# Expert stage of a graph-attention and mixture-of-experts layer: tiles of 384 rows in place of 512

## What was changed

`TILE` goes from 512 to 384. The number of 128-row chunks in a tile, `CH`, goes from 4 to 3, the tiles per list, `NT1`, from 38 to 49, and all tiles, `NT`, from 76 to 98. The buffers and PSUM tiles of the stage are shaped by `TILE` and shrink with it. The number of steps `KT` that the plan compares the counts with is now rounded up, from 32 to 43.

```diff
-TILE = 512
+TILE = 384
 CH = TILE // P
...
-    ROWS = 2 * TOKENS
     NL = E - 1
     NT1 = (TOKENS + NL * (TILE - 1)) // TILE
     NT = 2 * NT1
     CAP = TOKENS + TILE
+    KT = -(-TOKENS // TILE)
...
-    assert N == P and D == P and G % OCT == 0 and H % P == 0 and ROWS % TILE == 0 and NO % TOKR == 0
+    assert N == P and D == P and G % OCT == 0 and H % P == 0 and NO % TOKR == 0
...
-        kth = keep_to_route("kth", [P, TOKENS // TILE])
+        kth = keep_to_route("kth", [P, KT])
...
-            KT = TOKENS // TILE
...
-                    nc.gpsimd.iota(kth[:], pattern=[[TILE, TOKENS // TILE]], base=0, channel_multiplier=0,
+                    nc.gpsimd.iota(kth[:], pattern=[[TILE, KT]], base=0, channel_multiplier=0,
```

## The program it belongs to

```python
x = x + gnn(layernorm(x), adj, W, a)            # per graph, softmax over the neighbours
xt = x.reshape(16384, 128); xn = layernorm(xt)
top_p, top_idx = top_k(softmax(xn @ Wr + br), 2)
weights = top_p / top_p.sum(-1, keepdims=True)
xe = xn[None] * ln_g[:, None] + ln_b[:, None]
h = gelu(einsum('end,edh->enh', xe, W1) + b1[:, None])
y = einsum('enh,ehd->end', h, W2) + b2[:, None]
out = x + (weights * y[top_idx]).sum(1)
```

## Baseline

| what | value |
|---|---|
| median of three runs | 829.53 us |
| profiled execution, its time | 829.98 us |
| profiled execution, its span | 828.2 us |
| TensorE matmuls busy | 733.8 us (89%), 4145 instructions |
| TensorE weight loads busy | 612.9 us (74%), 4145 instructions |
| VectorE busy | 665.7 us (80%) |
| ScalarE busy | 592.5 us (72%) |
| GpSimd busy | 436.7 us (53%) |
| memory read and written by DMA | 131 GB/s over the span |

### Profiler output for the unedited kernel

How to read it: one execution, slowest core, us unless ns; L and a number is a source line. 1 busy time by engine, 2 the same in 40 slices (tenths; PEclk the granted TensorE clock), 3 DMA queues, 4 the chain that set the end, 5 groups by cost and what they waited for, 6 DMA issues and landing times.

```text
span 828.2 us, 19392 instructions
## 1 busy us (share of the span) xinstructions
PE 733.8 (89%) x4145; PEld 612.9 (74%) x4145; DVE 665.7 (80%) x2519; ACT 592.5 (72%) x1268; POOL 436.7 (53%) x462
## 2 busy tenths in 40 slices
PE   4879999999996139899999999999999999999990
PEld 4768888888885127677888888778888888888870
DVE  5589999999998827687788887778888888877870
ACT  3698998999983027677777777777777777777750
POOL 0001646465657702565666656665665666666663
PEclk9998998999996559999999999999999999999995
DMA  9502333421222675866657667796675646354410
GB/s 277 144 27 64 111 113 121 136 88 69 86 78 98 218 244 160 249 200 217 234 160 244 232 220 236 250 323 193 208 249 157 208 143 217 119 194 135 134 53 18
DMA packets 98784, 137.29 MB, mean 166 GB/s; under 512 B 11349, under 2 KB 79503, under 8 KB 98720
## 3 DMA queue, kind: packets, MB, share of 16 engines
q1 hardware_dynamic: 78848, 93.57, 36.5%
q0 software_dynamic: 18304, 42.39, 14.6%
q10 hardware_dynamic: 1568, 0.63, 0.3%
HBM read 53.19 MB, written 55.57 MB: 131 GB/s over the span
## 4 chain that ended last, share of the span: by engine, by line
PE 46%; DMA 4%; issue 4%; SPq 4%; DVE 2%; POOL 2%; ACT 1%; ACTq 0%; POOLq 0%; DVEq 0%
PE ps_l L1133 20%; PE ps_l L1145 19%; PE ps_x L1122 4%; PE ps_y L1154 3%; DMA xs<-first_rows 2%; POOL out L1220 1%; DMA second_rows<-xs 1%; SPq L1250 1%; DMA xs<-second_rows 1%; SPq L1249 1%; DVE hs L1202 1%; SPq L1233 1%; DVE xs L1212 1%; DVE hs L1194 1%; POOL second_rows L1226 1%
## 5 line engine op out<-in xcount | busy, mean ns | idle before, releaser
L1133 PE MATMUL ps_l<-xT,w1c 128*128 128x512 f32 x912 | 244.7, 404 | 2.1 <-DVE xT L1187 1.5
L1145 PE MATMUL ps_l<-hs,w2c 128*128 128x512 f32 x912 | 229.4, 400 | 0.0
L1226 POOL DMA_INDIRECT second_rows<-xs x152 | 153.7, 1011 | 131.7 <-DVE xs L1212 94.4
L1202 DVE TENSOR_TENSOR hs<-hf,hs 128x512 fp32r<-128x512 f32 x304 | 211.0, 700 | 10.5 <-ACT hs L1174 1.9
L1167 ACT ACTIVATE hf<-ps_l,bias 128x512 f32<-128x512 f32 x304 | 195.4, 689 | 21.4 <-PE ps_l L1133 7.4
L120 POOL DMA_INDIRECT first_rows<-stage x128 | 123.9, 968 | 160.7 <-DVE stage L735 124.3
L1220 POOL DMA_INDIRECT out<-xs x152 | 154.7, 1017 | 87.2 <-DVE xs L1212 49.8
L1133 PEld LDWEIGHTS ps_l<-xT,w1c 128*128 128x128 f32 x912 | 167.0, 190 | 36.5 <-issue 2.9
L1145 PEld LDWEIGHTS ps_l<-hs,w2c 128*128 128x128 f32 x912 | 165.8, 188 | 32.7
L1194 DVE CAST hs<-hf 128x512 fp32r<-128x512 f32 x152 | 78.0, 513 | 80.3 <-ACT hf L1167 79.3
L1180 ACT ACTIVATE yT<-ps_l,bias 128x512 f32<-128x512 f32 x76 | 52.4, 690 | 103.0 <-PE ps_l L1145 103.0
(11 more groups left out here) (150 smaller groups left out, 984.9 us busy)
## 6 DMA issues: line engine op xcount, KB each, us to landing
xs<-first_rows SPq DMA_DIRECT2D x38, 520.0 KB
xs<-second_rows SPq DMA_DIRECT2D x38, 516.0 KB
w1c<-w1s SPq DMA_DIRECT2D x31, 512.0 KB
w2c<-w2s SPq DMA_DIRECT2D x31, 512.0 KB, 3.0
tok<-in_x SPq DMA_DIRECT2D x15, 512.0 KB, 5.7
first_rows<-zeros SPq DMA_DIRECT2D x8, 520.0 KB, 5.6
second_rows<-zeros SPq DMA_DIRECT2D x8, 516.0 KB, 5.0
second_rows<-xs POOLq DMA_INDIRECT x152
```

The source lines that it names most:

```text
L1133: last = nc.tensor.matmul(ps_l1[c][:], w1c[r][:, a, c * P:(c + 1) * P], xT[r][:, b, :], start=(n == 0), stop=(n == 2))
L1145: last = nc.tensor.matmul(ps_l2[:], w2c[r][:, a, c * D:(c + 1) * D], hs[r][:, b, c, :], start=(c == 0 and n == 0), stop=(c == HC - 1 and n ...
L1202: nc.vector.tensor_tensor(hs[q % 2][:, 1, c, :], hf[c][:], hs[q % 2][:, 0, c, :].bitcast(F32), ALU.subtract).then_inc(low_ok, 1)
L1226: nc.gpsimd.indirect_dma_start(out=seconds_dram, out_offset=bass.IndirectOffsetOnAxis(ap=xs[q][:, c, 0:1].bitcast(I32), axis=0), in_=xs[q] ...
```

## On the chip

Run time went up by 4.6%.

With tiles of 384 rows the kernel takes 869.09 us (median of four runs, 866.85 to 872.0) against 830.4 us before on the same chip. The ratio is 1.0455, with a 95% interval of 1.0423 to 1.0487: slower by 4.5%. The prediction was 838 us, with 862 us as its upper end.

The account below looks back on a forecast made before the run. The prediction took TensorE to bound the expert stage. To 829.5 us it added 2.4 us of TensorE work, 4 us of exposed waits and 2 us for the plan, giving 838 us, between 821 and 862.

Parts of the forecast that it names:

- TensorE's own work: Expert stage: 384-column matmuls take 180 ns, a tile 4.98 us, so 98 tiles take 488 us, 2.4 us more.
- The handoffs: Expert stage: handoffs between engines keep their length while the other engines keep up, adding 4 us of exposed waits.
- The plan of the tiles: Ahead of the expert stage: the plan has 49 entries per list in place of 38, costing 2 us more.
- The slow side named in the prediction: Expert stage: weight loads do not shrink, the matmul pitch stays at 188 ns or above, total about 860 us.

## Looking back

### Why the prediction was wrong

**The main cause.** The kernel with 384 rows is slower because SyncE, which reads the tile table and issues the loads, needs about the same time per tile whatever the tile's size: 5.73 us with 512 rows and 5.55 us with 384. With 512 rows TensorE needed 6.39 us per tile and hid it; with 384 rows TensorE needs about 4.9 us, and SyncE sets the pitch. With up to two reads of the table fewer in each of SyncE's steps the kernel of 384 rows took 848.41 us in place of 869.09, and with rows ordered one tile earlier as well, into eight row buffers in place of six, 813.01 us. Two reads per tile added to the kernel of 512 rows brought it from 831.01 to 865.82 us.

**TensorE's own work (predicted 2.4 us more).** It was taken as 180 ns per matmul of 384 columns, 20 ns of it fixed, and 4.98 us per tile. The starts of layer-2 matmuls lie 175 ns apart in the median, where 512 columns have 231: that would leave a fixed part of 4 x 175 - 3 x 231 = 7 ns. Their means within a tile, 182.9 and 238.5 ns, leave 16 ns. So how much is fixed stays open. With fewer table reads and rows ordered a tile earlier, in the kernels of both sizes, the first layer-1 to the last layer-2 matmul took 486.4 us with 384 rows (4.93 us per tile) and 489.4 us with 512: 3.0 us less, not 2.4 more. The step was mis-sized by about 5 us.

**The handoffs (predicted 4 us of exposed waits).** This is the step that failed. The prediction said that the other engines keep up, and costed VectorE and ScalarE, which did keep up: with SyncE relieved and TensorE the bound again, they were busy 85 and 82 of 100 us. It put nothing for SyncE, which has no busy time in the profile. TensorE's waits for rows, without the one at the start of the stage (26.6 us before, 24.3 after), went from 6.4 to 47.8 us over the whole stage, 41.4 us more.

**The plan of the tiles (predicted 2 us).** VectorE's plan took 14.2 us before and 16.0 us after: the size was right. It did not make the stage start later, though: its first layer-1 matmul came 0.85 us earlier in the profiled run.

**What was left out on the other side.** From the last layer-2 matmul to the end, 22.4 us became 18.4 us, 4 us less. That smaller last tiles and scatters are the reason is not shown: with fewer reads and the earlier order of rows, the same stretch took 19.7 us with 384 rows and 17.8 us with 512.

**The sum.** First layer-1 matmul 0.85 us earlier, 41.4 us of waits for rows, 5.5 us more of the rest of the stage, 4.0 us less at the end: 42.1 us, the difference of the spans. The 5.5 us are, within 0.3 us, TensorE's busy time: 499.1 us in the stage where it was 493.3 before. They too came with the waits, for with fewer reads and the earlier order of rows the same tiles of 384 rows took 481.6 us of it. One part is the clock. In the kernel after, its granted share fell to 0.50 (1.2 in place of 2.4 GHz) four times inside the stage, at 328, 387, 421 and 656 us, each time behind about 3 us of waits for rows. That was 14 us in all; at half the clock I estimate that 7 us were lost by it. In the kernel before, and with both edits, it stayed at 1.00:

```profile
310.00:780.00 470.00, 463.15 (x2289) 378.42 (x2290) 383.42 (x855) 351.50 (x576) 282.86 (x279) 1.00 0.64 204
310.00:780.00 470.00, 424.44 (x2500) 402.22 (x2500) 349.17 (x912) 339.25 (x667) 255.59 (x245) 0.99 0.58 185
310.00:780.00 470.00, 465.92 (x2858) 455.81 (x2857) 394.14 (x1046) 381.35 (x765) 294.05 (x282) 1.00 0.63 203
```

(Columns: stretch, its length, busy us and instructions of TensorE's matmuls, its weight loads, VectorE, ScalarE and GpSimd, then the granted clock, DMA share and GB/s; rows: before, after, 384 rows with both edits.) Another part is that a tile with a wait took longer even without the wait itself and at full clock: 5.09 us against 4.95 us between 400 and 800 us. What makes that difference is not shown.

**The slow side named in the prediction.** It gave 860 us, if weight loads held the matmul pitch at 188 ns or above. The loads did show 189 ns, and the matmuls still started 175 ns apart, so the loads did not hold them. The time came out near 860 us by another way, SyncE's pace.

**What the profile had offered.** SyncE's two longest lines of waits in the kernel before sum to 43 us for TensorE in 400 us, so 0.7 us of slack per tile, for a change that takes 1.5 us off the tile. SyncE's own time of 5.73 us per tile could have been read from the same trace.

### What to carry to other kernels

Before tiles are made smaller, list what each queue does once per tile, the one that issues DMAs above all: table reads, checks, branches and issues do not shrink with the tile, and they have no share of busy time. Its slack is in its own list of waits; here that list was nearly empty when SyncE set the pace. When a queue is late, a longer lead for one of its transfers moves the wait to the next one: ordering rows a tile earlier gave 14.8 us alone, and TensorE then waited for weights. Take instructions off the queue first, then use the lead for the steps with many loads. The Trainium skill, DMA: Bandwidth & Descriptors, "Issuing engines are not separate DMA queues", says that issuing from several engines saves only the sequencer's time for it, usually small beside the transfer; here the issue alone agrees with that, 0.38 us beside 3.4 to 3.7 us to the landing, but with the reads around it SyncE's time was the pace of the stage, and whether a second issuing engine would have helped was not tried.

### What the runs showed of the hardware

- A read of a table entry by SyncE took 275 ns in the median and 261 to 900 ns, with 147 to 152 ns of register work and a check of 18 ns behind it. Two reads more per tile made its own step 1.2 us longer (5.73 to 6.90 us).
- A step of SyncE with one weight load more was 0.8 us longer (4.95, 5.74 and 6.54 us with none, one and two); the issue of one DMA took 0.38 us for rows and 0.50 us for weights.
- Back-to-back fp32r matmuls with a weight load each started 175 ns apart with 384 columns and 231 ns with 512, at a granted clock of 1.00. The 56 ns between them are 0.44 ns for each of 128 columns; the two widths leave a fixed part of 7 ns by the medians and 16 ns by the means.
- TensorE's granted clock fell to 0.50 four times in the stage of the changed kernel, each time behind about 3 us of waits for rows, and stayed at 1.00 from 310 to 780 us in the kernel before and in the one with 384 rows, fewer reads and the earlier order of rows, where it waited 8 and 5 us in the stage.
